# Preparing the FFN weights inside the attention stage, and one expert's matmuls between two groups of logits

**Profile.** The page is one execution under the profiler, slowest core; times in us unless marked ns, Lnnn a source line. Parts: engine busy times, 40 slices in busy tenths (PEclk is TensorE's granted clock), DMA queues, the critical chain, the costliest instruction groups (busy, mean ns, idle before and its releaser), DMA issues.

```text
span 488.5 us, 7301 instructions; the slowest of 8 cores (484.7 to 488.5 us)
## 1 busy us (share of the span) xinstructions
PE 461.6 (94%) x2701; PEld 243.8 (50%) x2701; DVE 286.1 (59%) x548; ACT 256.8 (53%) x387; POOL 314.9 (64%) x182
## 2 busy tenths in 40 slices
PE   4989999999999999999999999999998899978995
PEld 2555445454445445454455545545454463534795
DVE  5765654656565655656656665655369436693433
ACT  4764655555555555556455554545534755412554
POOL 4447686786979699698977979888964826000000
PEclk9999999999999999999999999999999979999998
DMA  3200001111020200105011000100003900000000
GB/s 112 39 13 0 2 1 34 27 35 34 0 45 2 33 17 15 35 2 82 2 32 30 8 22 2 34 8 17 22 2 85 256 5 1 2 0 1 1 1 12
DMA packets 30935, 13.07 MB, mean 27 GB/s; under 512 B 17450, under 2 KB 27828, under 8 KB 30900
## 3 DMA queue, kind: packets, MB, share of 16 engines
q1 hardware_dynamic: 30900, 12.60, 11.7%
HBM read 12.34 MB, written 0.19 MB: 26 GB/s over the span
## 4 chain that ended last, share of the span: by engine, by line
PE 85%; DVE 8%; ACT 4%; DMA 1%; issue 1%; POOL 1%; SPq 0%; DVEq 0%; POOLq 0%
PE pv L412 24%; PE scores L391 18%; PE mx L345 10%; PE misc L447 3%; PE misc L323 3%; DVE stats_half L1036 2%; PE misc L422 2%; PE misc L325 2%; PE misc L324 2%; PE A_half L1577 1%; PE scores L397 1%; PE B_half L1577 1%; PE B_half L1453 1%; PE misc L318 1%; PE misc L364 1%; DMA b_qk<-in_L_attn_b_qkv_dram 1%
## 5 line engine op out<-in xcount | busy, mean ns | idle before, releaser
L1026 POOL TENSOR_TENSOR key_sum<-key_sum,probs 128x1024 f32<-128x1024 f32 (+1 forms) x96 | 222.6, 2319 | 22.7 <-ACT probs L642 11.8
L791 DVE TENSOR_REDUCE maxima<-mx 128x2 f32<-128x1024 f32 x120 | 147.0, 1225 | 116.4 <-PE mx L345 116.3
L642 ACT ACTIVATE probs<-scores 128x1024 f32<-128x1024 f32 x128 | 124.4, 1023 | 65.8 <-PE scores L391 50.4
L412 PE MATMUL pv<-probs,v 128*64 128x512 f32 x512 | 123.8, 605 | 0.0
L345 PE MATMUL mx<-ka,q_hi 64*128 64x512 f32 x248 | 63.4, 508 | 0.0
L412 PEld LDWEIGHTS pv<-probs,v 128*64 128x64 f32 x512 | 31.1, 136 | 54.5 <-issue 47.1
L391 PE MATMUL scores<-q_hi,kd_hi 64*128 64x512 f32 x256 | 54.0, 417 | 0.0
L391 PE MATMUL scores<-q_lo,kd_hi 64*128 64x512 f32 x256 | 50.5, 390 | 0.0
L391 PE MATMUL scores<-q_hi,kd_lo 64*128 64x512 f32 x256 | 50.5, 389 | 0.0
L345 PEld LDWEIGHTS mx<-ka,q_hi 64*128 64x128 f32 x248 | 23.4, 185 | 43.3 <-issue 22.5
L1026 POOL TENSOR_TENSOR key_sum<-probs 128x1024 f32<-128x1024 f32 (+1 forms) x16 | 36.9, 2307 | 5.4 <-ACT probs L642 5.4
(11 more groups left out here) (340 smaller groups left out, 645.1 us busy)
## 6 DMA issues: line engine op xcount, KB each, us to landing
inv_sum<-inv_sums SPq DMA_DIRECT2D x28, 128.0 KB, 3.3
w_raw<-in_L_ffn_W_dram SPq DMA_DIRECT2D x8, 256.0 KB, 6.2
w<-in_L_ffn_W_dram SPq DMA_DIRECT2D x8, 256.0 KB, 7.1
w_raw<-in_L_attn_W_qkv_dram SPq DMA_DIRECT2D x8, 128.0 KB, 2.9
sum_cols<-row_sum SPq DMA_DIRECT2D x56, 1.0 KB, 1.7
x<-in_L_attn_data_dram SPq DMA_DIRECT2D x4, 128.0 KB, 3.0
probs<-in_L_attn_W_qkv_dram SPq DMA_DIRECT2D x2, 256.0 KB, 5.6
w_out<-in_L_attn_W_out_dram SPq DMA_DIRECT2D x1, 512.0 KB
```

The lines of the kernel that those rows point to most:

```text
L412: last = nc.tensor.matmul(pv[HALF[h], :], v[:, kt, cols], probs[:, u % RING, h, :], start=kt == 0, stop=kt == KEY_TILES - 1)
L642: nc.scalar.activation(probs[:, u % RING, :, :], scores[u % 2][:, :, :], ACT.Exp, scale=HD ** -0.5).then_inc(s["exp_done"], 1)
L791: nc.vector.tensor_reduce(maxima[:, i // 2, :, i % 2], mx[:, :, :], X, ALU.max).then_inc(s["mx_free"], 1)
L1026: nc.gpsimd.tensor_tensor(key_sum[half % 2][:, heads, :], old, probs[:, u % RING, heads, :], ALU.add).then_inc(s["keys_added"], 1)
```

**Old kernel.**

| what | before |
|---|---|
| median of 3 runs | 489.31 us (487.95 to 489.82) |
| the profiled execution | 490.3 us |
| span of its slowest core (core 1) | 488.5 us |
| spans of all cores | 484.7 to 488.5 us |
| TensorE busy, core 1 | 461.6 us (94%) |
| VectorE, ScalarE, GpSimd busy | 286.1, 256.8, 314.9 us |
| last attention output added to `y` | 373.1 us after the start |
| chain that ended last, by engine | PE 85%, DVE 8%, ACT 4% |

**Task.**

```python
x = x + ln(softmax_attention(ln(x)))      # 16 heads of 64, out projection to 128
x = x + ln(moe(ln(x)))                    # below
x = x + ln(linear_attention(ln(x)))       # 8 heads of 16, no softmax
x = x + ln(gelu_moe(ln(x)))               # 8 experts, 512 wide, top 2

def moe(x):
    spikes = sigmoid(x @ enc_W + enc_b)                 # 128 -> 256
    cont = spikes @ s2c_W + s2c_b                       # 256 -> 64
    logits = tanh(cont @ rW1 + rb1) @ rW2 + rb2         # 64 -> 64 -> 8
    gates = top2_softmax(logits)
    h = relu(einsum('nm,emh->enh', cont, We1) + be1)    # 8 experts, 64 -> 128
    out = einsum('enh,ehm->enm', h, We2) + be2
    mixed = einsum('enm,ne->nm', out, gates)
    s = sigmoid(mixed @ c2s_W + c2s_b)                  # 64 -> 256
    return layernorm(sigmoid(s @ dec_W + dec_b)) * g + b
```

**Change tried.** Rounded parts, remainders, transposes and constants of the first expert block and of the linear attention get buffers that live for the whole program, and are made in the attention stage: ScalarE's casts in periods 50 and 51, VectorE's small operations in period 57, TensorE's four transposes in period 58, GpSimd's memsets, selection matrix and remainders at the start of half-pairs 2, 4 and 13. The loads of these weights are issued in four groups instead of six. In the second stage the same instructions go away, and the hidden matmuls of expert 2 (first half of tokens) stand between the two groups of logits instead of behind them.

```diff
@@ places()
     elif p == 2:
-        early = [("q", st + 1, 0)] if nxt else []
+        early = [("q", st + 1, 0)] if nxt else [("turn_weights", 0)]
@@ attention, sync
-                if 1 <= st < LAST:
-                    load_ffn_weights(sp, m, s, st - 1, LAST - 1)
+                if 1 <= st < LAST - 2:
+                    load_ffn_weights(sp, m, s, st - 1, LAST - 3)
@@ attention, tensor
+                elif what == "turn_weights":
+                    pe.wait_ge(s["wo_ordered"], 1)
+                    out = take(name)
+                    for c in range(3):
+                        nc.tensor.transpose(out[:, c * P:(c + 1) * P], f.qkv_raw[:, c, :], m.ident[:, :])
+                    nc.tensor.transpose(out[:, 3 * P:4 * P], f.wo_ordered[:, :], m.ident[:, :]
+                                        ).then_inc(s["misc_full"], 1)
@@ attention, scalar
+                elif what == "turn_weights":
+                    ps = got(name)
+                    nc.scalar.copy(f.qkv_T[:, :, :], ps[:, 0:3 * P].rearrange("p (c d) -> p c d", c=3))
+                    nc.scalar.copy(f.wo_T[:, :], ps[:, 3 * P:4 * P]).then_inc(s["misc_free"], 1)
...
+                if n == (LAST - 1) * PERIODS + 2:
+                    act.wait_ge(s["ffn_loaded"], 16 * FFN_LOADS)
+                    nc.scalar.copy(f.e1_hi[:, :, :], f.e1_raw[:, :, :])
+                elif n == (LAST - 1) * PERIODS + 3:
+                    nc.scalar.copy(f.enc_hi[:, :], f.enc_raw[:, :])
+                    nc.scalar.copy(f.r1_hi[:, :], f.r1_raw[:, :])
+                    nc.scalar.copy(f.dec_bias[:, :], f.dec_b[0:M0, :]).then_inc(s["w_hi"], 1)
@@ attention, vector
+            def prepare_small():
+                dve.wait_ge(s["ffn_loaded"], 16 * FFN_LOADS)
+                dve.wait_ge(s["w_hi"], 1)
+                nc.vector.tensor_copy(f.wo_ordered[:, :].rearrange("p (d h) -> p d h", h=HEADS1),
+                                      f.wo[:, :].rearrange("p (h d) -> p d h", h=HEADS1)).then_inc(s["wo_ordered"], 1)
+                nc.vector.tensor_tensor(f.dec_bias[REST_ROW, :], f.dec_b[REST_ROW, :],
+                                        f.dec_bias[REST_ROW, :].bitcast(F32), ALU.subtract).then_inc(s["dec_bias"], 1)
+                for e in range(EXPERTS):
+                    nc.vector.memset(f.rank[:, e:e + 1], float(EXPERTS - e))
+                nc.vector.tensor_reduce(f.same_head[:, :], m.ident[:, :].rearrange("p (d h) -> p h d", h=HEADS1), X,
+                                        ALU.add).then_inc(s["same_head"], 1)
...
+                if n == LAST * PERIODS + 1:
+                    prepare_small()
@@ attention, gpsimd
+            def clear_buffers():
+                nc.gpsimd.memset(f.e1_lo[:, :, :].bitcast(F32), 0.0)
+                nc.gpsimd.memset(f.r1_lo[:, :].bitcast(F32), 0.0).then_inc(s["split"], 1)
...
+            def make_select():
+                made = m.xn[0][0:M0, :, 0:P].rearrange("e t (two m) -> e t two m", two=2)
+                nc.gpsimd.memset(made, 0.0).then_inc(s["select"], 1)
...
+            def rest_ffn_weights():
+                pool.wait_ge(s["w_hi"], 1)
+                for lo, raw_w, hi in ((f.enc_lo[:, :], f.enc_raw[:, :], f.enc_hi[:, :]),
+                                      (f.r1_lo[0:M0, :], f.r1_raw[0:M0, :], f.r1_hi[0:M0, :]),
+                                      (f.e1_lo[0:M0, :, :], f.e1_raw[0:M0, :, :], f.e1_hi[0:M0, :, :])):
+                    nc.gpsimd.tensor_tensor(lo, raw_w, hi.bitcast(F32), ALU.subtract).then_inc(s["split"], 1)
...
+                if half == 2:
+                    clear_buffers()
+                elif half == 4:
+                    make_select()
+                elif half == HALVES - 3:
+                    rest_ffn_weights()
@@ behind_attention, gpsimd: the memsets, the selection matrix and the remainders are gone
@@ behind_attention, tensor
-            prepare_weights()
-
+            keep_warm(nc, m, D[0], 7)
+            pe.wait_ge(s["var"][1], 1)
             keep_warm(nc, m, D[0], 5)
             pe.wait_ge(s["residual"], 2)
...
             for p in R2:
                 route(p)
                 expert_hidden(0, p)
-            for p in R2:
-                gate(p)
-            for e in range(2, EXPERTS):
+            gate(0)
+            expert_hidden(0, 2)
+            gate(1)
+            for e in range(3, EXPERTS):
                 expert_hidden(0, e)
@@ behind_attention, scalar
             norms[0].root(n[0], TILES)
-            act.wait_ge(s["weights_turned"], 1)
-            nc.scalar.copy(qkv_T[:, :, :], D[1][:, 0:3 * P].rearrange("p (c d) -> p c d", c=3))
-            nc.scalar.copy(wo_T[:, :], D[1][:, 3 * P:4 * P]).then_inc(s["weights_T"], 1)
-            nc.scalar.copy(enc_hi[:, :], w.enc_raw[:, :])
-            nc.scalar.copy(r1_hi[:, :], w.r1_raw[:, :])
-            nc.scalar.copy(dec_bias[:, :], w.dec_b[0:M0, :])
-            nc.scalar.copy(e1_hi[:, :, :], w.e1_raw[:, :, :]).then_inc(s["w_hi"], 1)
             norms[1].root(n[1], TILES)
@@ behind_attention, vector
             x_stats(0)
-            dve.wait_ge(s["ffn_loaded"], 16 * FFN_LOADS)
-            nc.vector.tensor_copy(wo_ordered[:, :].rearrange("p (d h) -> p d h", h=HEADS1),
-                                  w.wo[:, :].rearrange("p (h d) -> p d h", h=HEADS1)).then_inc(s["wo_ordered"], 1)
             residual(1, list_of(half(m.y, 1)), 0)
...
-            for e in range(EXPERTS):
-                last = nc.vector.memset(rank[:, e:e + 1], float(EXPERTS - e))
...
-            dve.wait_ge(s["w_hi"], 1)
-            nc.vector.tensor_tensor(dec_bias[REST_ROW, :], w.dec_b[REST_ROW, :], dec_bias[REST_ROW, :].bitcast(F32),
-                                    ALU.subtract).then_inc(s["dec_bias"], 1)
+            dve.wait_ge(s["same_head"], 1)
             find_gates()
```

More of the change, by code:

```diff
@@ L163, in sb @@
             return ctx.enter_context(nc.sbuf_tensor(name, shape, dt))
+        f = m.ffn
         w_raw, b_qk = m.w_raw, m.b_qk
@@ L1010, in normalise @@
                 nc.gpsimd.tensor_tensor(heads_out[:, :], raw[:, :], inv_sum[:, :], ALU.mult).then_inc(s["normalised"], 1)
+            def clear_buffers():
+                nc.gpsimd.memset(f.e1_lo[:, :, :].bitcast(F32), 0.0)
+                nc.gpsimd.memset(f.r1_lo[:, :].bitcast(F32), 0.0).then_inc(s["split"], 1)
+                for p in range(2):
+                    nc.gpsimd.memset(m.xn[p][:, :, P:P + 2], 1.0).then_inc(s["ones_behind"], 1)
+                nc.gpsimd.memset(f.two_rows[:, :].bitcast(F32), 0.0).then_inc(s["two_rows"], 1)
+                pool.wait_ge(s["two_rows"], 1)
+                for row in (LEAD_ROW, REST_ROW):
+                    nc.gpsimd.memset(f.two_rows[row, :].bitcast(F32), 1.0).then_inc(s["two_rows"], 1)
+                pool.wait_ge(s["split"], 1)
+                pool.wait_ge(s["two_rows"], 3)
@@ new lines, in make_select @@
+            def make_select():
+                made = m.xn[0][0:M0, :, 0:P].rearrange("e t (two m) -> e t two m", two=2)
+                nc.gpsimd.memset(made, 0.0).then_inc(s["select"], 1)
+                pool.wait_ge(s["select"], 1)
+                for turn, row in enumerate((0, BELOW)):
+                    nc.gpsimd.affine_select(out=made, in_=made, compare_op=ALU.not_equal, fill=1.0, base=-row,
+                                            pattern=[[-2, EXPERTS // 2], [-1, 2], [0, M0]], channel_multiplier=1
+                                            ).then_inc(s["select"], 1)
+                    pool.wait_ge(s["select"], turn + 2)
+                nc.gpsimd.tensor_copy(f.select[:, :, :, :], made).then_inc(s["select"], 1)
+                pool.wait_ge(s["select"], 4)
@@ L1190, in ffn_weights @@
     w.b1, w.b2 = sb("b1", [P, EXPERTS, HC]), sb("b2", [EXPERTS, P])
+    w.enc_hi, w.enc_lo = sb("enc_hi", [P, H0], F32R), sb("enc_lo", [P, H0], F32R)
+    w.r1_hi, w.r1_lo = sb("r1_hi", [P, M0], F32R), sb("r1_lo", [P, M0], F32R)
+    w.e1_hi, w.e1_lo = sb("e1_hi", [P, EXPERTS, P], F32R), sb("e1_lo", [P, EXPERTS, P], F32R)
+    w.qkv_T, w.wo_T = sb("qkv_T", [P, 3, P]), sb("wo_T", [P, P])
+    w.wo_ordered, w.same_head = sb("wo_ordered", [P, P]), sb("same_head", [P, HEADS1])
+    w.rank = sb("rank", [P, EXPERTS])
+    w.dec_bias, w.two_rows = sb("dec_bias", [M0, P], F32R), sb("two_rows", [M0, P], F32R)
+    w.select = sb("select", [M0, EXPERTS // 2, 2, M0], F32R)
+    m.xn = [sb(f"xn_half{p}", [P, TILES, P + 2]) for p in range(2)]
     m.n = []
@@ L1198, in ffn_weights @@
     m.own_shift = sb("own_shift", [P, 2, OWN_TILES])
+LEAD_ROW, REST_ROW = slice(0, 1), slice(32, 33)
+BELOW = P // 4
 def load_ffn_weights(sp, m, s, turn, turns):
@@ L1243, in behind_attention @@
         R2 = range(2)
[L1245 to L1253, removed]
+        enc_hi, enc_lo, r1_hi, r1_lo, e1_hi, e1_lo = w.enc_hi, w.enc_lo, w.r1_hi, w.r1_lo, w.e1_hi, w.e1_lo
+        qkv_T, wo_T, same_head, rank = w.qkv_T, w.wo_T, w.same_head, w.rank
+        dec_bias, two_rows, select, xn = w.dec_bias, w.two_rows, w.select, m.xn
```

(18 more changed lines are left out.)

**Estimate beforehand.** TensorE was taken to bound the attention, VectorE's norm chain the stretch behind it. About 0.9 us gained against 0.8 lost gave -0.1, with the clock chance about -0.8: 488.5 us, 8 in 10 between 485.8 and 490.5.

**Effect.** The edit cost 1.0% of the run time.

The changed kernel takes 494.1 and 495.6 us, against 489.7 us (median of 5) for the kernel before: the ratio is 1.0104, 95% interval 1.0081 to 1.0126, so about 5 us more. Three more executions of it took 546 to 550 us, with the cores of one die at a mean granted clock of 0.82 to 0.89, and executions of that kind are left out throughout. The profiled execution took 495.6 us.

What follows compares the result with a forecast made beforehand.

Steps and rivals of the forecast that it cites:

- TensorE sets the time in the attention, VectorE's norm chain behind it: Attention: TensorE busy 7.00 of 7.00 us between 350 and 357 us; afterwards VectorE's residual, statistics and norms until encoding.
- The chain gets 0.9 us shorter by the reordering of wo and by GpSimd being quiet beside the norm: Second stage before encoding: wo's reordering leaves, 0.52 us; first two norm applications lose up to 0.45; together about 0.9 us.
- with GpSimd idle: Norm chain: second two norm applications take 0.60 us with GpSimd idle, first two 1.05; up to 0.45 us should go.
- The work put into the attention adds at most 0.8 us for the transposes and perhaps 0.2 us of waits: Attention: four transposes, 0.82 us at most, leave TensorE's idle time; perhaps 0.2 us new waits; growth about 0.8 us.
- VectorE has room: Attention, 350 to 357 us: VectorE, ScalarE and, less so, GpSimd have room; moved pieces should fit in their gaps.
- The expert between the logits counts zero: Second stage: expert 2's matmuls only change places; gates come one expert later, with about as much slack; zero.
- The half clock may vanish, worth up to 2.5 us: Experts on core 1: half clock, 0.50 between 394 and 398 us, may vanish; chance a third, up to 2.5 us.

**Why the prediction was wrong.**

The forecast was 488.5 us, no change to slightly faster, with 0.12 for slower; the kernel became 1.04% slower (about 5 us).

**The main cause** is work that moved up on another engine and ran beside the critical chain. The change took from the head of GpSimd's second stage its list of memsets, selection matrix and weight remainders, and with the last remainder a wait for both norms of VectorE (`pool.wait_ge(s["xn_vector"], 2)`). GpSimd then began its split of W1 2.6 us after the last attention output instead of 10.1 (core 0), beside VectorE's residual and norms, which are the critical chain there. A residual instruction of 0.34 us then takes up to 1.42 us. The four of the second half take 4.1 us instead of 1.15 on core 0 and 1.5 to 3.0 on five others; on the two cores where GpSimd began latest (3.9 and 5.3 us after the last output) only the norms behind them were hit. The stretch from the last attention output to the first encode matmul grew from 9.3 to 11.4 us (10.0 to 13.0), where the forecast had 8.4. With the wait alone put back, so that GpSimd starts W1 only behind the norms, the stretch was 8.4 us on all cores and the time 491.4 us instead of 494 to 496. How much of the early start came from the shorter list and how much from the missing wait, no run separates.

Point by point:

- *TensorE sets the time in the attention, VectorE's norm chain behind it.* Right.
- *The chain gets 0.9 us shorter by the reordering of wo and by GpSimd being quiet beside the norm.* The sizes were right: 8.4 against 9.3 us is what came once GpSimd was held back. The step that failed is "with GpSimd idle". GpSimd was not idle after the change; its next piece moved up, and the chain got 2.1 us longer on a typical core. The forecast had read from the trace that GpSimd's work slows VectorE's norm (1.05 against 0.60 us for two instructions), used it as a gain, and did not ask what GpSimd would do with the time it won.
- *The work put into the attention adds at most 0.8 us for the transposes and perhaps 0.2 us of waits.* The forecast's sum took 0.8 us for both, though its own two terms make up to 1.0. With TensorE's wait gone, 0.6 us stayed, which fits the transposes. The waits were mis-sized: 1.1 to 1.6 us on seven cores and 2.6 on one instead of 0.2. The subtraction of 128 elements on one partition, 0.28 us at its old place, took 2.5 us between two maxima, beside a GpSimd addition of 2.4 us that it outlasted by 0.14 to 0.15 us on every core, and TensorE waited for the maxima behind it. With that one instruction back in the second stage the attention fell from 320.2 to 318.8 us; the kernel took 493.5 us, which by the times alone is not clear of the 494.1 and 495.6 us of the changed kernel. "VectorE has room" was true of its busy time, and said nothing of how long an instruction there would take.
- *The expert between the logits counts zero.* Wrong by 0.5 us. The forecast held that the gates had about one expert's time of slack, 0.66 us. They had 0.35: before, that is how long the gates lay ready until TensorE reached their transpose, on the cores at full clock. With the expert between the groups of logits the search for the gates began 2.8 us after the first logits matmul instead of 2.0, TensorE came to the transpose first and waited, and the stretch from the first logits to the first gate row grew from 8.7 to 9.2 us. With the logits in one group again it was 8.7.
- *The half clock may vanish, worth up to 2.5 us.* It did not vanish. Cores 0 and 7, the two slowest of the changed kernel, took 10.5 to 10.6 us from the logits to the gate rows instead of 9.2; core 0's granted clock averages 0.83 between 400 and 410 us. In the profiled execution before, cores 1 and 6 took 11.8 us instead of 8.7, so the loss there was smaller after the change, 1.3 us for 3.1. But with the three losses below removed one core had 11.8 us again, so no run shows that the change made it smaller.

The three losses explain the whole within what the times resolve. With all three removed (the split of W1 held until the norms are applied, the bias subtraction back in the second stage, the logits in one group) and the rest of the change left in, the kernel takes 489.3 us, ratio 1.0003 (0.9993 to 1.0013). The moves themselves are then worth +0.6 us in the attention and -0.9 us in the norm chain; a difference so small does not show in the times.

The page "SBUF — State Buffer" of the Trainium skill, section "Who interferes with whom", says that the two engines share one pair of SBUF ports, held by one of them at a time: a VectorE instruction with two SBUF inputs contends for it with a GpSimd instruction that reads SBUF, not with one that only writes it. The trace agrees: where GpSimd's instruction held it up, the residual (two SBUF inputs) ended 0.14 to 0.15 us behind that instruction, and the bias subtraction (two SBUF inputs) 0.14 to 0.15 us behind the addition. The same section lets instructions with at most one SBUF input pass outside two-port modes: the statistics (0.28 us) and the subtraction from PSUM (0.69 us) kept their durations beside GpSimd. It counts `tensor_scalar`, the instruction of the norm, among those that can use both ports, and the trace has it held up as well (0.34 to 1.28 and 1.42 us).

**What to carry to other kernels.**

When work is taken off an engine, look up what stands next in its queue, what releases it, and beside whose critical chain it will then run; a wait that goes away with the work behind it may be what kept two engines apart. Before a small instruction is moved into a "gap" of VectorE, look at what GpSimd does in that gap: its cost there can be GpSimd's instruction, not its own. And before independent work is put in front of a long dependent chain, compare the two paths to where they meet: here they had 0.35 us between them.

**What the runs showed of the hardware.**

- VectorE's 128x128 residual: 0.34 us alone, 0.69 to 0.80 beside GpSimd's cast of 0.61 us, 1.42 beside its subtraction of 1.26 us. Beside GpSimd's memset of 0.96 us, which only writes, it kept its 0.35 us (kernel before, core 0).
- It goes the other way too. On core 6 of the changed kernel the first residual began 0.11 us ahead of the first cast and kept its 0.35 us, and the cast took 0.71 us for 0.61 (below; the first line is all four residuals). On core 1 a residual began 0.07 us ahead and the cast took 0.74.

```profile
377.33 2.92 DVE L1133 SCALAR_TENSOR_TENSOR x<-y,rstd_half,x 128x128 f32<-128x128 f32 x4
377.44 0.71 POOL L1414 CAST w_hi<-w_raw 128x512 fp32r<-128x512 f32 x1 [2.55 <-DMA w_raw<-in_L_ffn_W_dram]
```

- Recorded starts that lie close do not tell who wins: residuals recorded 0.01 us ahead of GpSimd's subtraction still ended behind it (cores 0, 1, 2, 4 and 6). Ahead of the cast by 0.05 us, core 0's residual lost; by 0.04 us, core 3's kept its 0.35 us and the cast took 0.77.
- A small instruction was held up as long as a large one: 128 elements on one partition took 2.5 us for 0.28, beside GpSimd's addition of 2.4 us.
- Norm applications with one SBUF tensor as input are blocked too (0.34 to 1.28 and 1.42 us), while statistics beside the same GpSimd instructions are not (0.28 us).
